# Cross attention: one key rotation over a double table, three probability copies on ScalarE, the last key's probability on GpSimd

### What is the reference?

```python
def _L1_xattn_ref(q, k, v, attn_mask, key_padding_mask, Wq, Wk, Wv, Wo):
    ...
    qh = (q @ Wq.T).reshape(B, Tq, H, hd).transpose(0, 2, 1, 3)
    kh = (k @ Wk.T).reshape(B, Tk, H, hd).transpose(0, 2, 1, 3)
    vh = (v @ Wv.T).reshape(B, Tk, H, hd).transpose(0, 2, 1, 3)
    ...
    qh = apply_rope(qh, sin_q, cos_q)      # x * cos + rotate_half(x) * sin
    kh = apply_rope(kh, sin_k, cos_k)
    scores = jnp.einsum('bhqd,bhkd->bhqk', qh, kh) / np.sqrt(hd)
    scores = scores + attn_mask
    scores = jnp.where(key_padding_mask[:, None, None, :], NEG_INF, scores)
    attn = jax.nn.softmax(scores, axis=-1)
    out = jnp.einsum('bhqk,bhkd->bhqd', attn, vh)
    out = out.transpose(0, 2, 1, 3).reshape(B, Tq, H * hd)
    return out @ Wo.T
```

### Which lines change?

The two key products become one operation that reads the projected key twice and multiplies by a table of 2 x 257 columns. The copy of T2 moves from VectorE to ScalarE, between its second and third exponential. The widening of the last key's probability moves from ScalarE to GpSimd, behind the spreading of the reciprocal sums. Semaphore counts follow.

```diff
-                for part, keys in enumerate((kc, ks)):
+                for part in range(2):
                     for g in range(G):
...
-                        m = pe.matmul(pS[g][:, 0:J], qb[slot][r, part, j, :, :], keys[j % 2][r, :],
+                        m = pe.matmul(pS[g][:, 0:J], qb[slot][r, part, j, :, :], kr[j % 2][r, part, :],
                                       start=(part == 0), stop=(part == 1))
...
                     if some:
-                        pe.wait_ge(pa_copied, 2 * u)
+                        pe.wait_ge(pa_copied, 3 * u - 1)
                         p_transpose(*one, 3, (j, T3))
-                        pe.wait_ge(pd_copied, 2 * u - 1)
+                        pe.wait_ge(pa_copied, 3 * u)
                         v(*one, (j, VV))
...
-            def p_copy(t, slot, j):
-                u = BT * t + j
-                act.wait_ge(s_exp, G * u + G)
-                wait(act, v_made, u - 1)
-                act.activation(pl[j % 2][:, :, :], spread(sx[j % 2][:, :, LAST], 32), ACT.Copy).then_inc(p_spread, 1)
...
                     exp(t, slot, j, 1)
+                    if some:
+                        t_copy(*one, 2, (j, T2))
                     exp(t, slot, j, 2)
                     if some:
                         v_copy(*one, (j, VV))
                     exp(t, slot, j, 3)
-                    p_copy(t, slot, j)
...
+            def spread_p(t, slot, j):
+                u = BT * t + j
+                pool.wait_ge(s_exp, G * u + G)
+                wait(pool, v_made, u - 1)
+                pool.sem_inc(pool_waited, 1)
+                pool.tensor_copy(pl[j % 2][:, :, :], spread(sx[j % 2][:, :, LAST], 32)).then_inc(p_spread, 1)
...
                     if not (first and j < 2):
                         spread_r(*ago(t, slot, j, 2))
+                    if not (first and j == 0):
+                        spread_p(*ago(t, slot, j, 1))
                     if j == 0 and not last:
                         read_pad(t + 1, 1 - slot)
...
-                dve.tensor_tensor(kc[j % 2][:, :], pK[:, 0:J], cosk[:, :], ALU.mult).then_inc(k_ready, 1)
-                dve.tensor_tensor(ks[j % 2][:, :], pK[:, 0:J], sink[:, :], ALU.mult).then_inc(k_ready, 1)
+                dve.tensor_tensor(kr[j % 2][:, :, :], pK[:, 0:J].unsqueeze(1).broadcast_to([P, 2, J]), ktab[:, :, :],
+                                  ALU.mult).then_inc(k_ready, 1)
...
                     if not end:
                         rotate_k(u + 1, (j + 1) % BT)
-                    if some:
-                        t_copy(*one, 2, (j, T2))
```

More of the change, by code:

```diff
@@ L2091, in sem @@
             return sems[-1]
-        wq, wqr, wk, wv, wo, qtab, cosk, sink, hdiag, mask, hrow = preloaded
+        wq, wqr, wk, wv, wo, qtab, ktab, hdiag, mask, hrow = preloaded
         nmask = sb("mask_negated", [P, J])
@@ L2103, in stage_cross_attention @@
         ck = [sb(f"ctx_kept{i}", [P, BT, J]) for i in range(2)]
-        kc = [sb(f"k_cos{i}", [P, J]) for i in range(2)]
-        ks = [sb(f"k_sin{i}", [P, J]) for i in range(2)]
+        kr = [sb(f"k_rotated{i}", [P, 2, J]) for i in range(2)]
         mk, mp = sb("mask_kept", [P, BT, J]), sb("mask_pad", [P, BT, J])
@@ L2173, in scores @@
                 u = BT * t + j
-                pe.wait_ge(k_ready, 2 * u + 2)
+                pe.wait_ge(k_ready, u + 1)
                 pe.wait_ge(q_spread, t + 1)
                 wait(pe, s_masked, G * u)
-                for part, keys in enumerate((kc, ks)):
+                for part in range(2):
                     for g in range(G):
                         r = slice(32 * g, 32 * g + 32)
-                        m = pe.matmul(pS[g][:, 0:J], qb[slot][r, part, j, :, :], keys[j % 2][r, :],
+                        m = pe.matmul(pS[g][:, 0:J], qb[slot][r, part, j, :, :], kr[j % 2][r, part, :],
                                       start=(part == 0), stop=(part == 1))
@@ L2187, in kk @@
                     pe.wait_ge(ck_ready, t + 1)
-                wait(pe, k_ready, 2 * u)
+                wait(pe, k_ready, u)
                 pe.matmul(pK[:, 0:J], wk[:, :], ck[slot][:, j, :], start=True, stop=True).then_inc(k_made, 1)
@@ L2194, in o @@
                 pe.wait_ge(v_copied, u + 1)
-                pe.wait_ge(pa_copied, 2 * u + 2)
-                pe.wait_ge(pd_copied, 2 * u + 2)
+                pe.wait_ge(pa_copied, 3 * u + 3)
+                pe.wait_ge(pd_copied, u + 1)
                 dst = unit_bank(*at)
@@ L2255, in body @@
                         else:
-                            wait(pe, pd_copied, 2 * u - 2)
+                            wait(pe, pd_copied, u - 1)
                         p_transpose(*one, 0, (j, T0))
@@ L2276, in body @@
                     if more:
-                        pe.wait_ge(pa_copied, 2 * u - 1)
+                        pe.wait_ge(pa_copied, 3 * u - 2)
                         o(*two, (j, NO))
                     if some:
-                        pe.wait_ge(pa_copied, 2 * u)
+                        pe.wait_ge(pa_copied, 3 * u - 1)
                         p_transpose(*one, 3, (j, T3))
-                        pe.wait_ge(pd_copied, 2 * u - 1)
+                        pe.wait_ge(pa_copied, 3 * u)
                         v(*one, (j, VV))
@@ L2294, in body @@
                     u = BT * t + BT
-                    pe.wait_ge(pd_copied, 2 * u - 2)
+                    pe.wait_ge(pd_copied, u - 1)
                     p_transpose(t, slot, 3, 0, (0, T0))
@@ L2370, in body @@
                     t_copy(t, slot, 3, 1, (0, T1))
+                    t_copy(t, slot, 3, 2, (0, T2))
                     v_copy(t, slot, 3, (0, VV))
@@ L2442, in body @@
                     spread_r(t, slot, 2)
+                    spread_p(t, slot, 3)
                     spread_r(t, slot, 3)
@@ L2565, in body @@
                 if last:
-                    t_copy(t, slot, 3, 2, (0, T2))
                     o_mix(t, slot, 2, (0, NO))
@@ L2614, in build @@
                 ("w_q", [P, P]), ("w_q_swapped", [P, P]), ("w_k", [P, P]), ("w_v", [P, P]), ("w_out", [P, P]),
-                ("q_table", [P, 2, 2 * P]), ("cos_k", [P, J]), ("sin_k", [P, J]), ("head_in_group", [P, 4]),
+                ("q_table", [P, 2, 2 * P]), ("k_table", [P, 2, J]), ("head_in_group", [P, 4]),
                 ("mask", [P, J]), ("head_of_row", [P, 32]))]
@@ L2624, in build @@
             for_cross = [(t[tuple(slice(None) for _ in t.shape)], a["xat_" + n]) for t, n in zip(
-                xat, ("wq", "wq_rot", "wk", "wv", "wo", "q_table", "cos_k", "sin_k", "head_in_group", "mask", "head_of_row"))]
+                xat, ("wq", "wq_rot", "wk", "wv", "wo", "q_table", "k_table", "head_in_group", "mask", "head_of_row"))]
             for_clamped = [(t[tuple(slice(None) for _ in t.shape)], a[n]) for t, n in zip(
@@ L2725, in layouts @@
     cos, sin = np.tile(np.cos(angle).T, (16, 1)), np.tile((np.sin(angle) * sign).T, (16, 1))
-    o["xat_cos_k"], o["xat_sin_k"] = cos.astype(np.float32), sin[swap].astype(np.float32)
+    o["xat_k_table"] = np.stack([cos, sin[swap]], 1).astype(np.float32)
     cq, sq = (np.tile(v[:, :S], (1, BT)) / -np.sqrt(8) for v in (cos, sin))
```

### Where does the old version spend its time?

One profiled execution on the slowest core, in us unless ns is written; L12 is line 12 of the kernel. 1 busy time (PEld: TensorE's weight loads), 2 busy tenths in 40 slices (PEclk: granted clock), 3 DMA queues, 4 the chain that ended last, 5 costly groups with the idle time before them and its releaser, 6 DMA issues. The chain is left out here.

```text
span 2237.5 us, 80353 instructions
## 1 busy us (share of the span) xinstructions
PE 2061.6 (92%) x27341; PEld 1519.6 (68%) x27342; DVE 1563.5 (70%) x5619; ACT 1272.5 (57%) x3620; POOL 1097.6 (49%) x1151
## 2 busy tenths in 40 slices
PE   7899999988999899988999999999789999989993
PEld 5577777765767677766777777777456666665992
DVE  6878888865777743347999899989666666653542
ACT  5555565556888433336777777777545555532330
POOL 2233434434888200007777777777266666615115
PEclk9999999998999899998999999999899999979997
DMA  6610000000000000001111111111310000001112
GB/s 217 201 64 0 0 0 0 0 1 1 0 0 0 1 1 0 0 9 43 37 35 35 35 35 41 41 35 57 124 53 0 0 0 0 0 2 43 46 41 77
DMA packets 42521, 71.61 MB, mean 32 GB/s; under 512 B 6336, under 2 KB 30912, under 8 KB 41792
## 3 DMA queue, kind: packets, MB, share of 16 engines
q1 hardware_dynamic: 39104, 63.63, 9.0%
q0 software_dynamic: 3328, 6.82, 0.9%
HBM read 61.00 MB, written 9.44 MB: 31 GB/s over the span
## 5 line engine op out<-in xcount | busy, mean ns | idle before, releaser
L2334 ACT ACTIVATE xat_scores<-xat_scores,xat_least 128x257 f32<-128x257 f32 x512 | 258.5, 505 | 83.8 <-DVE xat_least L2475 83.6
L2475 DVE CUSTOM_DVE_ANT_0 xat_scores<-bank,xat_mask_b 128x257 f32<-128x257 f32 x512 | 203.1, 420 | 51.5 <-PE bank L2180 44.9
L1111 POOL TENSOR_TENSOR gqa_rnorm<-gqa_norm_min,gqa_minus_half 128x12 f32<-128x12 f32 x64 | 145.8, 2278 | 103.7 <-DVE gqa_norm_min L1188 103.7
L2236 PE MATMUL bank<-ident,xat_scores 128*128 128x128 f32 x1024 | 189.5, 288 | 0.2 <-DVE xat_p_T L2482 0.2
L751 POOL TENSOR_TENSOR lin_q_softmax<-lin_q_exp,lin_q_rsum 128x512 f32<-128x512 f32 x64 | 66.7, 1042 | 225.2 <-DVE lin_q_rsum L812 225.2
L2236 PEld LDWEIGHTS bank<-ident,xat_scores 128*128 128x128 f32 x1024 | 116.0, 141 | 81.9 <-issue 43.6
L1754 DVE SCALAR_TENSOR_TENSOR X<-bank,expert_shares,X 128x128 f32 (+1 forms) x256 | 72.2, 344 | 130.7 <-PE bank L1668 130.4
L1691 ACT ACTIVATE moe_gelu<-bank 128x512 f32<-128x512 f32 x128 | 76.4, 598 | 146.0 <-PE bank L1658 146.0
L1429 POOL TENSOR_TENSOR bat_scores<-bat_scores,bat_max 128x512 f32<-128x512 f32 x128 | 130.4, 1041 | 32.6 <-DVE bat_max L1461 32.6
L1668 PEld LDWEIGHTS bank<-moe_w,moe_gelu 128*128 128x128 f32 x1024 | 124.2, 192 | 30.8 <-issue 18.4
L1461 DVE CUSTOM_DVE_ANT_0 bat_scores<-bank,bat_causal_add 128x128 f32<-128x128 f32 x512 | 110.7, 286 | 47.0 <-PE bank L1317 47.0
(11 more groups left out here) (325 smaller groups left out, 5891.7 us busy)
## 6 DMA issues: line engine op xcount, KB each, us to landing
glu_ctx_N<-in_ctxN SPq DMA_DIRECT2D x32, 576.0 KB, 3.7
xat_ctx_T<-in_ctxT SPq DMA_DIRECT2D x32, 516.0 KB, 3.6
xat_pad<-in_xat_pad SPq DMA_DIRECT2D x32, 128.5 KB, 3.3
expert_w<-in_glx_w SPq DMA_DIRECT2D x1, 4096.0 KB, 14.6
slot_rows<-gqa_zero_rows SPq DMA_DIRECT2D x1, 2560.0 KB, 11.0
slt_rows<-slot_rows SPq DMA_DIRECT2D x40, 64.0 KB, 1.8
slot_results<-slt_y POOLq DMA_DIRECT2D x40, 64.0 KB, 1.8
moe_w<-in_moe_w SPq DMA_DIRECT2D x2, 1024.0 KB, 5.9
```

The source lines that it names most:

```text
L1111: pool.tensor_tensor(rn[h][:, :], sm[h][:, :], half_neg[:, :], ALU.pow).then_inc(rnorm, 1)
L2236: m = pe.transpose(dst[:, c * P:(c + 1) * P], sx[j % 2][:, g, c * P:(c + 1) * P], k.ident[:, :])
L2334: act.activation(sx[j % 2][:, g, :], sx[j % 2][:, g, :], ACT.Exp, bias=mn[j % 2][g][:, 0:1], scale=-1.0, accum_out=sm[j % 2][:, g:g + 1]). ...
L2475: dve.tensor_tensor_reduce(sx[j % 2][:, g, :], pS[g][:, 0:J], mb[slot][:, j, :], 1.0, BIG, ALU.add, ALU.min, mn[j % 2][g][:, 0:1]).then_in ...
```

### How fast was the old version?

| | |
|---|---|
| time, median of three | 2236.22 us |
| the profiled execution, its span | 2237.5 us |
| cross attention, first to last exponential | 1017 to 1588 us |
| busy from 1300 to 1400 us: PE, PEld, DVE, ACT, POOL | 98.4%, 72.9%, 90.6%, 78.6%, 71.8% |
| granted clock there | 1.00 |
| mean of one: L2334 exponential (ACT) | 505 ns |
| L2347 copy of T0, T1 (ACT) | 377 ns |
| L2482 copy of T2, T3 (DVE) | 416 ns |
| L2463, L2464 key products (DVE) | 421, 416 ns |
| L2341 last key's probability (ACT) | 309 ns |

### Faster or slower?

The kernel now needs 1.1% more time.

The changed kernel took 2262.97 us (2261.5 to 2264.03), against 2236.73 us for the kernel before measured beside it: a ratio of 1.0111 (95% interval 1.0096 to 1.0125), so 26.2 us slower. The direction was forecast; of the size, 12 us, it was less than half.

A forecast was written before the change was run, and what follows sets the result against it. It held that no engine has much room in cross attention, so the order of waits decides. Per tile 0.24 + 0.15 + 0.05 = 0.44 us, 14 us over 32 tiles, rounded down to 12: 2248 us, range 2230 to 2263.

The forecast's parts named there:

- TensorE's value matmuls will wait for the late copy: First batch of a tile: value matmuls wait for the third transpose's copy on ScalarE, starting at 1306.10 instead of 1305.69.
- Of the 0.76 us from the value matmuls to the next scores, 0.17 us is a wait for VectorE that goes away, so j = 0 loses 0.24 us: First batch of a tile: without the 0.17 us wait for VectorE's last minimum, next scores start at 1306.69, not 1306.45.
- All tiles are alike: Cross attention: one tile's lengthening of about 0.44 us was applied to all 32 tiles, giving 14 us.
- The other batches lose 0.05 us each, as TensorE's waits for the scaled output take up the delay, and the spreading adds 0.05 in the third: Other three batches: waits mostly swallow TensorE's 0.4 us delay, leaving 0.05 us each; GpSimd's later spreading may add 0.05.
- VectorE's saving in the other three batches is worth nothing, as the output mix, its first step on TensorE's output, waits for TensorE: Other three batches: the output mix starts 0.07 us after the last output matmul, so VectorE's saving cannot move it up.
- The sum of 14 us, rounded down to 12: Whole kernel: 32 tiles at about 0.44 us make 14 us slower, rounded down for overlap to 12 us.

### Why the kernel became slower, and by twice what was predicted

The changed kernel took 26.2 us more (2262.97 against 2236.73 us). The main cause: the copy of the third probability transpose went behind ScalarE's second exponential. In the first batch of a tile it then ended about 3.5 us after the scores began, and TensorE, which needs that PSUM bank for its value matmuls, loaded their weights at 3.57 us instead of 3.17. With this one copy moved ahead of that exponential, still on ScalarE, the changed kernel went from 1.0111 to 1.0037 of the kernel before, so its place was worth about 16.6 us of 26.2. The second cause: in the second batch of a tile GpSimd, which now widens the last key's probability, idled 0.75 us for the last exponential before it began its two mask operations, and TensorE loaded the reciprocal sums of the third batch 0.21 us later; with the widening put back on ScalarE alone the ratio went from 1.0111 to 1.0076, about 7.8 us. With both mended the kernel took 2238.86 us against 2238.52 before.

Point by point, with j = 0 to 3 for the four batches of a tile, of which there are 32:

- *TensorE's value matmuls will wait for the late copy.* Right, and close in size: predicted 0.41 us later, measured 0.40 (3.17 to 3.57 us after the scores).
- *Of the 0.76 us from the value matmuls to the next scores, 0.17 us is a wait for VectorE that goes away, so j = 0 loses 0.24 us.* This step failed. The trace put those 0.17 us down to VectorE's last minimum. In the changed kernel that minimum was ready 0.91 us before the scores, and the stretch still took 0.75 us, with the same 0.17 us now put down to nothing outside TensorE. With the rotation alone made shorter the minimum was ready 0.20 us before the scores instead of 0.14, and it also took 0.75 us (1303.25 to 1304.00), and the kernel's time did not move. So VectorE did not set it; TensorE spends it in any case. So j = 0 lost 0.39 us in every second tile (3.93 to 4.31 us between scores, as means), not 0.24.
- *All tiles are alike.* Not so, and the prediction took this for granted: one turn of the engines' loop is two tiles. In the tiles where it starts anew j = 0 grew by 0.54 us (4.07 to 4.61). There VectorE's first minimum was ready 1.92 us after the scores before and 2.07 in the changed kernel, against 1.76 in the other tiles in both; ScalarE's copy behind the exponentials ended at 3.81 us and the values were loaded at 3.86 instead of 3.32. The further 0.15 us stand in every traced kernel in which ScalarE makes this copy (2.07 to 2.09 us), and in none in which VectorE makes it (1.92 or 1.93); why VectorE starts later there is not shown. On average j = 0 lost 0.47 us against the predicted 0.24. This is the term that was mis-sized most.
- *The other batches lose 0.05 us each, as TensorE's waits for the scaled output take up the delay, and the spreading adds 0.05 in the third.* Right in kind: measured 0.12, 0.17 and 0.00 against 0.05, 0.10 and 0.05, and those waits fell from 15 us in 400 to 3.2. The third batch's loss goes with GpSimd's: with the widening back on ScalarE it took 4.73 us again. But only part of it is GpSimd's lateness. The spreading ended at 2.07 us, where it had ended at 1.91 to 2.05 before without any cost; in the changed kernel TensorE's sequencer takes two more instructions behind its wait for the spread sums, and the load came 0.27 us behind the spreading. With the rotation alone joined the sequencer's order was the same as in the changed kernel, and a spreading that ended at 1.99 us was followed by the load at 2.29 instead of 2.13. The prediction did not have this.
- *VectorE's saving in the other three batches is worth nothing, as the output mix, its first step on TensorE's output, waits for TensorE.* Right; and in j = 0 the mix did move up, from 3.71 to 3.32 us after the scores, without any gain. The mix came to wait 31.8 us in 400 for TensorE's output, the joined rotation alone measured 1.0004 (0.9995 to 1.0014), and with all of VectorE's saving kept and both causes mended the kernel measured 0.9999 (0.9989 to 1.0009).
- *The sum of 14 us, rounded down to 12.* There was no ground for rounding down. In the middle of the stage the loss is 0.77 us a tile, not 0.44, which makes 24.6 us in 32.

VectorE was 90.6% busy, and taking about 0.4 us from it in every batch gained nothing: in the two kernels with both causes mended it was 81.6% and 82.2% busy, at 1.0005 and 0.9999 of the time. The Trainium skill, Perfetto Trace Analysis, "Identifying the Most-Contended Engine", says to find the most occupied engine and work on that first; these runs do not bear that out for this stage, where the time per batch was set by a chain through TensorE, ScalarE's copies and GpSimd's spreading. The page's next section, "Optimization Strategy", says to look at an engine's gaps and at which semaphore ends them. The runs agree with it for one gap: the 15.9 us in 400 that TensorE waited for ScalarE's copy went when the copy was moved up. For another the releaser named was the wrong one: the 0.17 us ahead of the scores, put down to VectorE, stayed when VectorE was early.

What stays open: the two traced executions differ by 24.7 us, of which 22.3 lie within the stage; the changed one also began it 1.4 us later and took 1.0 us longer behind it. The kernels traced here began the stage anywhere between 1011.8 and 1018.6 us, though ahead of it they differ only in the load of the rotation's table, so that part is within the scatter between executions. Why the stage's first tiles lost less than 0.77 us each was not traced.

### What carries over to other kernels?

When an operation moves to a less busy engine, its cost is set by where it stands in that engine's fixed order: work out when its input, the operation ahead of it and its consumer are due, and put it ahead of anything that waits for something else. A PSUM ring makes a copy urgent for a consumer that does not read it. A short operation that waits must not stand ahead of a long one that could run, and a wait whose length stays when its named releaser comes earlier is no gain to count on.

### What did the runs show of the hardware?

- One VectorE product over 514 elements from PSUM took 0.69 us; the next operation started 0.61 us after its start. Two over 257 took 0.42 and 0.42 us and held the engine 0.34 and 0.33 us from start to start, 0.67 us together. Joining them saved only 0.06 us; their durations in the trace (0.42 + 0.42 against 0.69) suggest more than twice that.
- The widening of the last key's probability took 0.29 us on GpSimd and 0.31 us on ScalarE, so for this strided one-input copy of 128 x 128 elements the engines took nearly the same time.
- Two ScalarE copies in a row took 0.64 us together where one takes 0.37: they overlap by 0.1 us.
- Where TensorE's sequencer took two more instructions behind its wait for GpSimd's spreading, the weight load started 0.27 us behind the end of the spreading; with that wait the last ahead of the load it started 0.08 us behind it at the least.
